# Projection with queries and keys ahead of the gates, a first attention unit in parts, and an output stage with a place for every chunk

## The edit

In the projection, p comes first, then queries and keys with their squares, then clock and gates; the maximum of p moves up in VectorE's order, ScalarE's square root moves ahead of its Exp and Ln, and the stores of gates and clock move from GpSimd to SyncE. In attention, the first unit of each half is loaded in four transfers with semaphores of their own, its high part is made by ScalarE and its low part by VectorE, SyncE stores both, VectorE takes the second unit's sums ahead of the first's scaling; high and low have two buffers, and the ring of key buffers has 7 places in place of 8. The output stage has all 8 chunks of x2 in SBUF; SyncE issues every load at once and then the stores, ScalarE multiplies by the root, and VectorE takes statistics two chunks ahead and does the last sum in place.

```diff
...
-                sp.wait_ge(s_wr, USES * c + 2 + KT)
+                sp.wait_ge(s_wr, USES * c + KT)
                 sp.dma_start(pt_dram[bass.ds(c, 1)].rearrange("a p m n -> p (a m) n"), px[:, :, :]).then_inc(s_ptout, 16)
+                if before:
+                    store(c - 1)
+
+            def store(c):
+                sp.wait_ge(s_gexp, c + 1)
+                sp.dma_start(gt_dram[bass.ds(c, 1)].rearrange("a p m n -> p (a m) n"), gex[:, :, :]).then_inc(s_gtout, 16)
+                sp.wait_ge(s_qkt, BACK * (c + 1))
+                sp.dma_start(clk_dram[bass.ds(c, 1)].rearrange("a h d n -> h (a d) n"),
+                             clkt[:, :].rearrange("h (a n) -> h a n", a=1).to_broadcast([H, DH, CH])).then_inc(s_clkout, 16)
 
             chunks(sp, body)
+            store(NCH - 1)
...
                 dve.wait_ge(s_sq, TPC * (c + 1))
                 v.tensor_reduce(ssq[:, :, :].rearrange("p t h -> p (t h)"), by_head(sq), AX.X, ALU.add).then_inc(s_ssq, 1)
+                dve.wait_ge(s_wr, USES * c + KT)
+                v.tensor_reduce(keep["pmax"][:, :, bass.ds(c, 1)].rearrange("p m a -> p (m a)"), px[:, :, :], AX.X,
+                                ALU.max).then_inc(s_pmax, 1)
                 if after:
                     second_norm(st, c + 1)
...
-                dve.wait_ge(s_wr, USES * c + 2 + KT)
-                v.tensor_reduce(keep["pmax"][:, :, bass.ds(c, 1)].rearrange("p m a -> p (m a)"), px[:, :, :], AX.X,
-                                ALU.max).then_inc(s_pmax, 1)
...
-                if before:
-                    store(c - 1)
...
             def body(c, before, after):
-                act.wait_ge(s_softclk, c)
-                for use in range(2):
-                    act.wait_ge(s_w, USES * c + use + 1)
-                    lo = KT * CH + use * 2 * H
-                    s.activation(gx[:, lo:lo + 2 * H], ps_w[:, use, 0:2 * H], ACT.Copy).then_inc(s_wr, 1)
-
                 act.wait_ge(s_pmax, c)
                 act.wait_ge(s_ptout, 16 * c)
                 for m in range(KT):
-                    use = 2 + m
+                    act.wait_ge(s_w, USES * c + m + 1)
+                    s.activation(px[:, m, :], ps_w[:, m % 2, :], ACT.Identity,
+                                 bias=gpb[:, KT + m:KT + m + 1]).then_inc(s_wr, 1)
+
+                act.wait_ge(s_ssq, c)
+                for t in range(TPC):
+                    act.wait_ge(s_qk, TPC * c + t + 1)
+                    s.activation(sq[:, t, :], ps_qk[:, t, :], ACT.Square).then_inc(s_sq, 1)
+
+                act.wait_ge(s_softclk, c)
+                for i in range(2):
+                    use = KT + i
                     act.wait_ge(s_w, USES * c + use + 1)
-                    s.activation(px[:, m, :], ps_w[:, use % 2, :], ACT.Identity,
-                                 bias=gpb[:, KT + m:KT + m + 1]).then_inc(s_wr, 1)
+                    lo = KT * CH + i * 2 * H
+                    s.activation(gx[:, lo:lo + 2 * H], ps_w[:, use % 2, 0:2 * H], ACT.Copy).then_inc(s_wr, 1)
                 for m in range(KT):
                     use = 2 + KT + m
...
                 act.wait_ge(s_wr, USES * c + 2 + 2 * KT)
                 s.activation(ga[:, :], gx[:, :], ACT.Abs).then_inc(s_abs, 1)
+
+                act.wait_ge(s_qkn, c)
+                act.wait_ge(s_ssq, c + 1)
+                s.activation(nrm[:, :, :], ssq[:, :, :], ACT.Sqrt).then_inc(s_nrm, 1)
                 act.wait_ge(s_abs, c + 1)
                 s.activation(ga[:, :], ga[:, :], ACT.Exp, scale=-1.0).then_inc(s_exp, 1)
                 if before:
                     gates(c - 1)
-
-                act.wait_ge(s_ssq, c)
-                for t in range(TPC):
-                    act.wait_ge(s_qk, TPC * c + t + 1)
-                    s.activation(sq[:, t, :], ps_qk[:, t, :], ACT.Square).then_inc(s_sq, 1)
                 act.wait_ge(s_exp, c + 1)
                 s.activation(gl[:, :], ga[:, :], ACT.Ln, bias=1.0).then_inc(s_ln, 1)
-
-                act.wait_ge(s_qkn, c)
-                act.wait_ge(s_ssq, c + 1)
-                s.activation(nrm[:, :, :], ssq[:, :, :], ACT.Sqrt).then_inc(s_nrm, 1)
                 if before:
                     turned_back(c - 1)
...
             def body(c, before, after):
                 pe.wait_ge(s_xnt, c + 1)
-                for use in range(2):
+                def features(use, lo):
                     out = bank(c, use)
+                    for k in range(KT):
+                        ins = m_.matmul(out, wgp[:, k, lo:lo + P], xnt[:, k, :], start=(k == 0), stop=(k == KT - 1))
+                    ins.then_inc(s_w, 1)
+
+                for m in range(KT):
+                    features(m, (KT + m) * P)
+
+                pe.wait_ge(s_qkn, c)
+                for t in range(TPC):
+                    tok = slice(t * P, (t + 1) * P)
+                    for k in range(KT):
+                        ins = m_.matmul(ps_qk[:, t, :], xnt[:, k, tok], wqk[:, k, :], start=(k == 0), stop=(k == KT - 1))
+                    ins.then_inc(s_qk, 1)
+                for i in range(2):
+                    out = bank(c, KT + i)
                     for t in range(2):
-                        tok = slice((2 * use + t) * P, (2 * use + t + 1) * P)
+                        tok = slice((2 * i + t) * P, (2 * i + t + 1) * P)
                         for k in range(KT):
                             m_.matmul(out[:, t * H:(t + 1) * H], xnt[:, k, tok], wc[:, k, :], start=(k == 0), stop=False)
                         ins = m_.matmul(out[:, t * H:(t + 1) * H], ones[0:1, 0:P], clockb[0:1, :], start=False, stop=True)
                     ins.then_inc(s_w, 1)
-                for m in range(2 * KT):
-
-                    out = bank(c, 2 + m)
-                    col = (KT + m if m < KT else m - KT) * P
-                    for k in range(KT):
-                        ins = m_.matmul(out, wgp[:, k, col:col + P], xnt[:, k, :], start=(k == 0), stop=(k == KT - 1))
-                    ins.then_inc(s_w, 1)
-
-                pe.wait_ge(s_qkn, c)
-                for t in range(TPC):
-                    tok = slice(t * P, (t + 1) * P)
-                    for k in range(KT):
-                        ins = m_.matmul(ps_qk[:, t, :], xnt[:, k, tok], wqk[:, k, :], start=(k == 0), stop=(k == KT - 1))
-                    ins.then_inc(s_qk, 1)
+                for m in range(KT):
+                    features(2 + KT + m, m * P)
                 if before:
                     turn_back(c - 1)
...
-    SRING, KRING, ERING, ORING, LAG = 3, 8, 4, 3, 2
+    SRING, KRING, ERING, ORING, LAG = 3, 7, 4, 3, 2
...
-        high = sb("high", [P, 2, CH], F32R)
-        low = sb("low", [P, 2, CH], F32R)
+        high = [sb(f"high{m}", [P, 2, CH], F32R) for m in range(KT)]
+        low = [sb(f"low{m}", [P, 2, CH], F32R) for m in range(KT)]
...
+            def store_first(m):
+                sp.wait_ge(s_high, m + 1)
+                for w in range(2):
+                    for r in HIGH[w]:
+                        sp.dma_start(rows_out[w, r, m, 0], high[m][:, w, :].bitcast(F32)).then_inc(s_rows0[m], 16)
+                sp.wait_ge(s_low, m + 1)
+                for w in range(2):
+                    sp.dma_start(rows_out[w, LOW[w], m, 0], low[m][:, w, :].bitcast(F32)).then_inc(s_rows0[m], 16)
+
             for m in range(KT):
-                sp.dma_start(unit[m][:, :, :], units[m, 0]).then_inc(s_first[m], 16)
+                for w in (POS, CLOCK):
+                    sp.dma_start(unit[m][:, w, :], units[m, 0, :, w]).then_inc(s_first[m, POS], 16)
+                sp.dma_start(unit[m][:, GATE, :], units[m, 0, :, GATE]).then_inc(s_first[m, GATE], 16)
+                sp.dma_start(unit[m][:, Q:K + 1, :], units[m, 0, :, Q:K + 1]).then_inc(s_first[m, Q], 16)
             sp.dma_start(causal[:, :], a["causal"]).then_inc(s_const, 16)
             for n, (c, g) in enumerate(GROUPS):
+                if c == 0 and g % 2 == 0:
+                    store_first(g // 2)
...
-
-                    sp.wait_ge(s_rows[g // 2], 16 * STORES * (c + 1))
+                    stored(sp, c, g // 2)
...
                 pool.wait_ge(s_full, u + 1)
-
-                if u:
-                    before = u - 1
-                    pool.wait_ge(s_rows[before % KT], 16 * STORES * (before // KT + 1))
-                g_.tensor_copy(high[:, :, :], full[:, :, :]).then_inc(s_high, 1)
...
-                g_.tensor_tensor(low[:, :, :], full[:, :, :], high[:, :, :].bitcast(F32), ALU.subtract).then_inc(s_low, 1)
-                pool.wait_ge(s_low, u + 1)
-                for w in range(2):
-                    pool.dma_start(rows_out[w, LOW[w], m, c], low[:, w, :].bitcast(F32)).then_inc(s_rows[m], 16)
+                if c:
+
+                    stored(pool, c - 1, m)
+                    g_.tensor_copy(high[m][:, :, :], full[:, :, :]).then_inc(s_high, 1)
+                    pool.wait_ge(s_high, u + 1)
+                    for w in range(2):
+                        for r in HIGH[w]:
```

(219 more changed lines are left out.)

## The program it belongs to

```python
x0 = _layernorm(x); xn = _layernorm(x0) * ln1_g + ln1_b
q, k = l2norm(xn @ Wq), l2norm(xn @ Wk)          # by head: 16 heads of 16
v = xn @ Wv
clock = softplus(xn @ clock_w + clock_b)          # one per head
q, k = rope(q), rope(k)
gj = -softplus(xn @ gate_w + gate_b)
gcp = exp(clip(cumsum(gj), -60, 50))
p = xn @ p_w + p_b
p_exp = exp(p - max over time of p) * clock
q = q * gcp / (cumsum(p_exp) + 1e-8)
k = k / (gcp + 1e-8) * p_exp
attn = softmax(causal(q @ k.T / 4)); out = attn @ v
...
x = x + _layernorm(ffn(_layernorm(x)))            # the output stage: x2 + layernorm(y)
```

## The kernel as it stood

| | |
|---|---|
| time, median of 3 runs | 2455.58 us (2455.5 to 2455.73) |
| profiled execution: its own time, its span | 2452.44 us, 2450.4 us |
| projection, one head-sum of VectorE (L269) to the next | 38.85 us (128.80 to 167.65) |
| attention: first load issued, first scores | 365.53 us, 410.70 us |
| output stage | 2382.2 us to the end |
| busy share: TensorE, VectorE, ScalarE, GpSimd | 85%, 47%, 60%, 36% |

### One profiled run, no edit

One profiled execution on the slowest core, in us unless ns is written; L12 is line 12 of the kernel. 1 busy time (PEld: TensorE's weight loads), 2 busy tenths in 40 slices (PEclk: granted clock), 3 DMA queues, 4 the chain that ended last, 5 costly groups with the idle time before them and its releaser, 6 DMA issues. The chain is left out here.

```text
span 2450.4 us, 36938 instructions
## 1 busy us (share of the span) xinstructions
PE 2077.8 (85%) x11830; PEld 1119.9 (46%) x11831; DVE 1155.1 (47%) x2163; ACT 1479.1 (60%) x1882; POOL 870.2 (36%) x686
## 2 busy tenths in 40 slices
PE   4778741689999999999999995999967999999970
PEld 3444420223232322222222222666746888888860
DVE  4877855776535324124111111566644555555543
ACT  2354431479999999999999992233223444444430
POOL 1433425443312112101100001343324777777764
PEclk9788775589999999999999997999978999999985
DMA  3233246677665445423322203111102323233214
GB/s 83 69 94 103 69 98 174 157 168 177 144 150 126 100 104 128 117 74 95 91 68 69 63 27 100 52 61 52 35 26 88 96 90 93 93 90 95 91 60 128
DMA packets 130012, 232.64 MB, mean 95 GB/s; under 512 B 28145, under 2 KB 51953, under 8 KB 129906
## 3 DMA queue, kind: packets, MB, share of 16 engines
q1 hardware_dynamic: 98322, 158.28, 24.4%
q0 software_dynamic: 23136, 60.35, 10.0%
q10 hardware_dynamic: 8448, 12.58, 1.4%
HBM read 164.01 MB, written 67.11 MB: 94 GB/s over the span
## 5 line engine op out<-in xcount | busy, mean ns | idle before, releaser
L786 ACT ACTIVATE ex<-ps_s 128x1024 f32<-128x1024 f32 (+3 forms) x1152 | 984.9, 1141 | 105.6 <-DVE ps_s L888 97.2
L804 PE MATMUL ps_s<-qs,ks 48*128 48x512 f32 (+3 forms) x2304 | 504.0, 481 | 107.7 <-DMA ks<-rows_scratch 55.7
L819 PE MATMUL ps_o<-ex,vx 128*32 128x512 f32 (+3 forms) x4608 | 588.5, 584 | 0.4 <-ACT ex L786 0.4
L804 PEld LDWEIGHTS ps_s<-qs,ks 48*128 48x128 f32 x2304 | 216.2, 188 | 675.3 <-ACT ex L786 485.9
L888 DVE TENSOR_TENSOR ps_s<-ps_s,causal 128x256 f32<-128x256 f32 x256 | 102.1, 429 | 637.1 <-PE ps_s L804 637.1
L1675 DVE SCALAR_TENSOR_TENSOR y<-ps_yy,comb,y 128x256 f32 x480 | 199.2, 477 | 149.8 <-issue 146.0
L1607 POOL TENSOR_TENSOR wl<-raw,wh 128x768 fp32r<-128x768 f32 x122 | 225.9, 1852 | 24.3 <-ACT wh L1582 24.2
L1613 POOL TENSOR_TENSOR hlo<-hh,hhi 128x512 fp32r<-128x512 f32 x120 | 156.1, 1301 | 142.8 <-ACT hhi L1593 142.8
L1589 ACT ACTIVATE sg<-ps_g 128x512 f32<-128x512 f32 x120 | 71.8, 598 | 184.7 <-PE ps_u L1627 184.6
L819 PEld LDWEIGHTS ps_o<-ex,vx 128*32 128x32 f32 x4608 | 91.8, 109 | 138.6 <-issue 121.0
L1627 PE MATMUL ps_yy<-wh,hhi 128*128 128x256 f32 x480 | 136.4, 284 | 5.2 <-issue 4.5
(11 more groups left out here) (193 smaller groups left out, 3045.9 us busy)
## 6 DMA issues: line engine op xcount, KB each, us to landing
ks<-rows_scratch SPq DMA_DIRECT2D x288, 192.0 KB, 4.4
raw<-in_experts_w SPq DMA_DIRECT2D x122, 384.0 KB, 3.0
unit_in<-unit_scratch POOLq DMA_DIRECT2D x14, 1280.0 KB, 12.1
rows_scratch<-high POOLq DMA_DIRECT2D x64, 256.0 KB, 6.1
qs<-rows_scratch SPq DMA_DIRECT2D x64, 192.0 KB, 3.8
unit_scratch<-qkt ACTq DMA_DIRECT2D x8, 1024.0 KB, 4.2
rows_scratch<-low POOLq DMA_DIRECT2D x32, 256.0 KB, 6.3
att_scratch<-att_out SPq DMA_DIRECT2D x32, 256.0 KB, 3.8
```

Source lines behind the costliest of these rows:

```text
L786: s.activation(ex[step % ERING][:, 2 * p:2 * p + 2, off:], ps_s[u % SRING][:, :, off:], ACT.Exp, scale=DH ** -0.5 / QSCALE).then_inc(s_ex, 1)
L804: ins = t_.matmul(ps_s[u % SRING][:, i, off:], ks[s % KRING][lo:lo + SROWS, p, j * P:(j + 1) * P], qs[n % 2][lo:lo + SROWS, p, off:], star ...
L819: ins = t_.matmul(ps_o[n % 2][h * VW:(h + 1) * VW, off:], vx[:, kb, head, :], ex[step % ERING][:, h, off:], start=opens(step), stop=closes ...
```

## Measured

New time over old: 0.9765, so faster.

The changed kernel takes 2397.33 us (median of 4 runs, 2395.17 to 2400.94) against 2455.54 us of the kernel before: the ratio is 0.9765, with a 95% interval of 0.9748 to 0.9782. The profiled execution took 2396.89 us with a span of 2394.8 us; that of the kernel before took 2452.44 us, so the two traces differ by 55.6 us where the medians differ by 58.2.

What follows compares the result with a forecast made beforehand. The prediction took a TensorE and ScalarE loop to bound the projection and VectorE the new output stage. Savings of 8 + 1 + 9 + 27 = 45 us gave 2411 us, range 2388 to 2432.

Steps and rivals of the forecast that it cites:

- the three terms: Savings forecast by stretch: projection 8 us plus 1 for the last clock store, start of attention 9, output stage 27.
- the output stage: Serial chain of 68.20 us becomes bound by VectorE, about 4.1 us a chunk, 41 us in all; saves 27.
- the last chunk: Projection: the last chunk gains some 8 us, since its squares no longer follow the gates.
- hardly less than now: Projection: a loop over TensorE and ScalarE of about 38 us a chunk replaces the period of 38.85 us.
- The strongest way to be slower: Projection: TensorE runs values and p features at its lower clock, about 8 us more in seven chunks; 2475 us; slower 0.03.
- Start of attention: From the first unit's load to the first scores: loading by parts and moving work off GpSimd together save 9 us.
- The first step: Start of attention: loading the first unit by parts lets the exponential start 4 us earlier.
- ScalarE, VectorE and SyncE in place of GpSimd save about 5 us between the product and the stored rows: Start of attention: the second step, making and storing the high and low parts without GpSimd, worth about 5 us.

## Looking back

### Why the prediction was right or wrong

The time was forecast as 2411 us, 45 us less, and came as 2397.33 us, 58 us less. The direction and the range held. Of the three terms one was too small by ten, one by eleven, and one, of nine, was not there. That the sum erred by only 13 us is in part luck: the nine that never came hid as much of the twenty-one that the other two lacked.

**The main cause is the output stage, and its term was mis-sized.** The forecast was right that a serial chain of 68.20 us, with VectorE busy for only 25.37, would become a pipeline bound by VectorE. It put a chunk at 4.1 us, though the row that it cites, 25.37 us of VectorE for eight chunks, gives 3.2; the last store at 6, and the stage at 41. Measured are 3.29 us a chunk, 3.4 us from the last sum to the end of the span, and 31.2 in all. Put alone into the kernel before, the new stage took 31.2 us and the time fell by 38.2 us, from 2453.61 to 2415.45. With the loads kept from running ahead of the sums, and the arithmetic as in the changed kernel, the stage took 54.7 us with the same busy time on VectorE (26.9 us): 23.5 of the 37 us are transfers that no longer stand between one chunk's sum and the next. The other 13.5 us came with the new split of work among the engines, which was not taken apart.

**Projection: the last chunk right, the loop's gain taken as nothing.** The forecast gave 8 us for the last chunk, and that stretch gave 9.4 (67.59 to 58.21). Its reason fits: the last chunk's sum of squares started 12.7 us after the chunk was turned in for the products, in place of 26.3. For the other chunks it said that a loop over TensorE and ScalarE of about 38 us would replace the old period of 38.85, "hardly less than now", and took no gain from it. The loop was there, at 37.56 us a chunk. "Hardly less" is the step that failed: its own two figures differ by 0.85 us, about 5 us in six chunks, and both were off. The old period of 38.85 was read off one pair of chunks; it averages 39.1 us between the sums of squares and 39.70 from turning in to turning in, where single ones run from 38.3 to 43.1. After the change the latter average is 37.86, and six times that difference is 11.0 us. With the 9.4 us of the last chunk that is the 20.3 us by which the attention's first load came earlier; the first chunk gave nothing, as forecast (33.18 to 33.66 us). That the loop is not VectorE's is supported by the kernel whose gate and clock stores went back to GpSimd (2399.93 us): VectorE's wait for x, 2.04 us, went, one of 1.85 us for the squares came, and the period stayed 37.56 us. That the new order on TensorE and ScalarE makes this gain was read from the two traces and was not run by itself.

The strongest way to be slower was TensorE at its lower clock for the values and the p products. (Its 2475 us does not follow from its words: 8 us in each of seven chunks on top of 2411 is 2467.) Over the six chunks the granted clock rose instead, from 0.80 to 0.86, and TensorE was busy 162.8 us with the same 600 products in place of 180.7. In one chunk of each kernel, p's eight products took 5.43 us before, where TensorE had stood 3.12 us and began at the lower level (0.50, or 1.2 GHz), and 3.69 us after, all at the upper one (1.00, or 2.4 GHz), where it had stood 1.77 us since the turning in. The values did become slower: on the average 485 ns for one product in place of 454, while a product of p or of the gates took 634 in place of 750. So a part of the loop's gain may be the clock that came with the order; no run separates the two.

**Start of attention: 9 us forecast, 0.07 us measured.** The first step held: loads by parts let the exponential start 4.76 us earlier after its load. Two steps ate 4.1 of it, and 0.6 more went between the load of the queries and the scores (9.06 to 9.70 us).
- Between the exponential and the product of the scaled queries and keys 2.1 us were lost (11.85 to 13.92 us). VectorE takes the second unit's sums while GpSimd multiplies for the first, and both slow down: a 128x512 TENSOR_SCALAR of 0.42 us took 1.24, a 128x512 product on GpSimd took 2.06 us in place of 1.26.
- "ScalarE, VectorE and SyncE in place of GpSimd save about 5 us between the product and the stored rows" is the step that failed. That stretch grew from 15.64 to 17.62 us. The parts are ready earlier (5.77 us from the product to the issue of the low part, in place of 8.30), but what follows is 1536 KB of stores on their way to DRAM, and with GpSimd freed from them its next load of 1280 KB starts at 364.58 us, ahead of the stores. With that load held until the rows had landed, the wait behind the low part's issue fell from 11.85 to 8.10 us, and the stretch from the product to 15.0, at 2393.66 us for the kernel. So the collision explains 2.6 us of it. What remains is the landing of the rows itself: 11.6 us from the first store's issue to the load of the queries, and with GpSimd issuing the stores 11.2. The forecast priced the engines' instructions and took the landing as following them.

The Trainium skill ("DMA: Bandwidth & Descriptors", Issuing engines are not separate DMA queues) says that transfers of all issuing engines run on the same 16 DMA engines and interleave, and that issuing elsewhere saves only the time to issue. The trace agrees on both counts: a load from GpSimd delayed stores from SyncE by 3.75 us, and moving the stores to GpSimd changed 15.0 us to 14.88.

Why 1536 KB of rows needs 11 to 12 us, when the output stage moves 269 GB/s, was not settled: during the wait behind the low part's issue the DMA engines showed a busy share of 0.46 with the next load held.

### What to carry to other kernels

Price a stage that becomes a pipeline by its busiest engine's row, and look for the transfers that still stand in its order: loads that may run ahead were worth 23.5 us here, and the new split of the arithmetic 13.5. Read a loop's period from the whole stage, not from one turn, and multiply even a small difference by the turns. When an engine is freed of stores, ask which transfer it will issue next, and whether that meets the stores on the same DMA engines.

### What the runs showed of the hardware that was not expected

- VectorE and GpSimd delayed each other when both worked in SBUF: 0.42 to 1.24 us and 0.42 to 1.48 us for two TENSOR_SCALAR of 128x512 on VectorE, 1.28 to 2.16 us for a scan, 1.26 to 2.06 us for a product on GpSimd. The Trainium skill ("SBUF — State Buffer", SBUF: two separate sides) tells of one port pair that the two engines share and lock for a whole instruction; the trace agrees. In the kernel whose next loads were held and whose rows GpSimd stored, a product of VectorE that takes 1.22 us alone started 0.57 us into one of GpSimd, which ended at 365.82 us, and ended at 366.91: its 2.28 us are the rest of GpSimd's product and about its own length.
- Issuing a transfer from SyncE took 0.37 us in quiet stretches, and much longer behind earlier ones: 3.25 to 3.34 us for the load of x in the projection, 3.31 us for two stores of the low part. Here none of it set the time: with the stores of the rows issued by GpSimd in 3.8 us in place of 6.8 us the rows were no earlier, and with the gate and clock stores on GpSimd the load of x took 0.39 us to issue and the projection's period stayed 37.56 us.
